# Bias band and identity made on the chip, other load order, more warm-up products, GpSimd's roots earlier

### What does this kernel compute?

```
x:[4,1024,128] f32; W:[128,128], b:[128]; 16 experts of 64 hidden columns, top 2, and a shared one
f = x @ W + b
e = f f^T + clip(|i - j|, 0, 10) * 0.01          # distance bias
x = layernorm(x + softmax(e) @ f)
r = sigmoid(x @ gate_w + gate_b); take the top 2, divide by their sum
y = x + mlp_shared(x) + sum over the two of value * mlp_expert(x)
out = layernorm(x + y)                            # mlp: (silu(x wg) * (x wu)) wd
```

### Which lines change?

The bias band (96 KB) and the identity (64 KB of the constants) are no longer loaded. GpSimd writes column number less row number (`iota`), and VectorE makes the identity and the band from it ahead of its other work. The rows of x are loaded before the remaining constants. TensorE gets an eighth warm-up product ahead of W W^T and one between W W^T and q. GpSimd's first root stands ahead of piece 5 of the expert weights, its second ahead of piece 7, and the product `gated(6)` ahead of the last down-weight split.

```diff
-    N_WARM = 7
+    N_WARM = 8
...
-            sp.dma_start(bias[:, T_BAND:T_BAND + N_BAND], band_d).then_inc(band_in, 16)
+            sp.dma_start(xn[:], xn_d).then_inc(xn_in, 16)
             sp.dma_start(const[:], const_d).then_inc(const_in, 16)
-            sp.dma_start(xn[:], xn_d).then_inc(xn_in, 16)
             sp.dma_start(up_raw[:], up_d).then_inc(up_in, 16)
...
             pool.memset(minus_half[:], -0.5).then_inc(half_ok, 1)
+            pool.iota(steps[:], [[1, BW]], base=-MAX_DISTANCE, channel_multiplier=-1,
+                      allow_small_or_imprecise_dtypes=True).then_inc(steps_ok, 1)
             pool.memset(bias[:, 0:T_BAND], 0.0).then_inc(zero_ok, 1)
-            pool.memset(bias[:, T_BAND + N_BAND:], 0.0).then_inc(zero_ok, 1)
+            pool.memset(bias[:, T_BAND + BW:], 0.0).then_inc(zero_ok, 1)
...
-                pool.tensor_tensor(ident_2[:], ident, ident, ALU.add).then_inc(const_ok, 1)
-                pool.tensor_scalar(centre[:], ident, -1.0 / P, None, ALU.add).then_inc(const_ok, 1)
+                pool.wait_ge(ident_ok, 1)
+                pool.tensor_tensor(ident_2[:], ident[:], ident[:], ALU.add).then_inc(const_ok, 1)
+                pool.tensor_scalar(centre[:], ident[:], -1.0 / P, None, ALU.add).then_inc(const_ok, 1)
...
             split_up(4)
+            root(0)
             split_up(5)
-            root(0)
             split_up(6)
+            root(1)
             split_up(7)
             split_up(8)
-            root(1)
             pool.wait_ge(dn_in, 16)
             split_dn(0)
             split_dn(1)
+            gated(6)
             split_dn(2)
-            gated(6)
             gated(8)
...
             def transpose_p(k, part):
                 if k == 0:
-                    pe.wait_ge(const_in, 16)
+                    pe.wait_ge(ident_ok, 1)
...
             fill(N_WARM, WARM_BANK)
             square_w()
+            fill(1, WARM_BANK)
             project(0)
...
+            def identity_and_band():
+                dve.wait_ge(steps_ok, 1)
+                dve.tensor_scalar(ident[:], steps[:, MAX_DISTANCE:MAX_DISTANCE + P], 0.0, None, ALU.is_equal).then_inc(ident_ok, 1)
+                dve.scalar_tensor_tensor(far[:], steps[:], -1.0, steps[:], ALU.mult, ALU.max).then_inc(far_ok, 1)
+                dve.wait_ge(far_ok, 1)
+                dve.tensor_scalar(far[:], far[:], float(MAX_DISTANCE), None, ALU.min).then_inc(far_ok, 1)
+                dve.wait_ge(far_ok, 2)
+                dve.tensor_scalar(bias[:, T_BAND:T_BAND + BW], far[:], SCALE, -MAX_DISTANCE * SCALE, ALU.mult,
+                                  ALU.add).then_inc(band_ok, 1)
...
                 if k == 0:
                     dve.wait_ge(zero_ok, 2)
-                    dve.wait_ge(band_in, 16)
+                    dve.wait_ge(band_ok, 1)
...
+            identity_and_band()
             keep_a()
```

More of the change, by code:

```diff
@@ L43, in dram @@
         return nc.dram_tensor(name, shape, F32, kind=kind).ap()
-    C_BROW, C_GW, C_GB = P, 2 * P, 2 * P + E
-    N_CONST = 2 * P + 64
-    N_BAND = 192
+    C_BROW, C_GW, C_GB = 0, P, P + E
+    N_CONST = P + 64
     T_BAND = (QT - 1) * P
@@ L52, in build @@
     const_d = dram("const", [P, N_CONST])
-    band_d = dram("band", [P, N_BAND])
     xn_d = dram("xn", [P, KT + 1, P])
@@ L77, in build @@
         W = xn[:, KT, :]
-        ident, b_row = const[:, 0:P], const[:, C_BROW:C_GW]
+        b_row = const[:, C_BROW:C_GW]
         gate_w, gate_b = const[:, C_GW:C_GB], const[:, C_GB:C_GB + E]
+        steps, ident, far = sb("steps", [P, BW]), sb("ident", [P, P]), sb("far", [P, BW])
         ident_2 = sb("ident_2", [P, P], F32R)
@@ L194, in dve_lo @@
             return sum(p in DVE_LO for p in range(q + 1))
-        wt_in, x_in, x_in1, x_in2, band_in, const_in, xn_in, up_in, dn_in, sel_in, out_done = (sem(n) for n in (
-            "wt_in", "x_in", "x_in1", "x_in2", "band_in", "const_in", "xn_in", "up_in", "dn_in", "sel_in", "out_done"))
-        (pool_step, const_ok, up_ok, dn_hi_ok, dn_lo_ok, half_ok, rstd_ok, h_lo_ok, fill_ok, zero_ok, x_lo_ok,
+        wt_in, x_in, x_in1, x_in2, const_in, xn_in, up_in, dn_in, sel_in, out_done = (sem(n) for n in (
+            "wt_in", "x_in", "x_in1", "x_in2", "const_in", "xn_in", "up_in", "dn_in", "sel_in", "out_done"))
+        (pool_step, const_ok, up_ok, dn_hi_ok, dn_lo_ok, half_ok, steps_ok, rstd_ok, h_lo_ok, fill_ok, zero_ok, x_lo_ok,
          xb_ok, su_pool_ok) = (sem(n) for n in (
-            "pool_step", "const_ok", "up_ok", "dn_hi_ok", "dn_lo_ok", "half_ok", "rstd_ok", "h_lo_ok", "fill_ok",
+            "pool_step", "const_ok", "up_ok", "dn_hi_ok", "dn_lo_ok", "half_ok", "steps_ok", "rstd_ok", "h_lo_ok", "fill_ok",
             "zero_ok", "x_lo_ok", "xb_ok", "su_pool_ok"))
@@ L211, in build @@
             "h_hi_ok", "sg_sh_ok", "hs_hi_ok", "sel_ok", "yT_ok", "res_act_ok", "u_ok", "dn_mean_ok", "dn_c_ok", "square_ok", "std2_ok"))
-        (a_ok, xT_lo_ok, q_lo_ok, max_ok, pT_lo_ok, rz_ok, oT_ok, y_ok, stats_ok, aggr_ok, eps_ok, x1_dve_ok, shift_ok, x1T_lo_ok, zb_ok,
+        (ident_ok, far_ok, band_ok, a_ok, xT_lo_ok, q_lo_ok, max_ok, pT_lo_ok, rz_ok, oT_ok, y_ok, stats_ok, aggr_ok, eps_ok, x1_dve_ok, shift_ok, x1T_lo_ok, zb_ok,
          z_ok, z_sq_ok, tiny_ok, safe_ok, z_rcp_ok, sig_1_ok, sig_ok, top_all_ok, top_ok, rest_ok, sum_ok, top_rcp_ok,
@@ L216, in build @@
          rstd2_ok, res_ok) = (sem(n) for n in (
-            "a_ok", "xT_lo_ok", "q_lo_ok", "max_ok", "pT_lo_ok", "rz_ok", "oT_ok", "y_ok", "stats_ok", "aggr_ok", "eps_ok", "x1_dve_ok",
+            "ident_ok", "far_ok", "band_ok", "a_ok", "xT_lo_ok", "q_lo_ok", "max_ok", "pT_lo_ok", "rz_ok", "oT_ok", "y_ok", "stats_ok", "aggr_ok", "eps_ok", "x1_dve_ok",
             "shift_ok", "x1T_lo_ok", "zb_ok", "z_ok", "z_sq_ok", "tiny_ok", "safe_ok", "z_rcp_ok", "sig_1_ok", "sig_ok",
@@ L409, in transpose_p @@
                 if k == 0:
-                    pe.wait_ge(const_in, 16)
+                    pe.wait_ge(ident_ok, 1)
                 pe.wait_ge(max_ok, k + 1)
                 for j in range(TB):
-                    last = pe.transpose(bank(T_BANK[k] + part, j * P, (j + 1) * P), h[:, NB * k + part, j * P:(j + 1) * P], ident)
+                    last = pe.transpose(bank(T_BANK[k] + part, j * P, (j + 1) * P), h[:, NB * k + part, j * P:(j + 1) * P], ident[:])
                 last.then_inc(pT_ps, 1)
@@ L450, in transpose_x1 @@
                 for j in range(HT):
-                    last = pe.transpose(bank(X1_BANK[half], j * P, (j + 1) * P), x1[:, half * HT + j, :], ident)
+                    last = pe.transpose(bank(X1_BANK[half], j * P, (j + 1) * P), x1[:, half * HT + j, :], ident[:])
                 last.then_inc(x1T_ps, 1)
@@ L506, in transpose_gates @@
                     last = pe.transpose(bank(GT_BANK, t * P, (t + 1) * P),
-                                        g_hl[:, t, :, :].rearrange("p g c -> p (g c)").bitcast(F32), ident)
+                                        g_hl[:, t, :, :].rearrange("p g c -> p (g c)").bitcast(F32), ident[:])
                 last.then_inc(gT_ps, 1)
@@ L1092, in constants @@
 def constants(E, I):
-    d = np.abs(np.arange(P)[:, None] + MAX_DISTANCE - np.arange(BW)[None, :]).astype(np.float32)
-    band = np.zeros((P, 192), np.float32)
-    band[:, 0:BW] = np.minimum(d, np.float32(MAX_DISTANCE)) * np.float32(SCALE) - np.float32(MAX_DISTANCE * SCALE)
     expert = 2 * np.arange(E // 2)[:, None] + np.arange(P)[None, :] // I
@@ L1100, in constants @@
     sel = (own[:, None] == (np.arange(2 * E) % E)[None, :, None, None]).astype(np.float32)
-    return np.eye(P, dtype=np.float32), band, np.ascontiguousarray(sel.reshape(P, -1, P))
+    return np.ascontiguousarray(sel.reshape(P, -1, P))
 def kernel(L0_attn_x, L0_attn_W, L0_attn_b, L0_ffn_gate_w, L0_ffn_gate_b, L0_ffn_shared_wg, L0_ffn_shared_wu,
@@ L1113 @@
     OWN = S // 2
-    ident, band, sel = constants(E, I)
+    sel = constants(E, I)
     W, b = np.asarray(L0_attn_W), np.asarray(L0_attn_b)
@@ L1118 @@
     wt[:, 0:P], wt[:, P] = W.T, b
-    const = np.zeros((P, 2 * P + 64), np.float32)
-    const[:, 0:P], const[:, P:2 * P] = ident, b[None]
-    const[:, 2 * P:2 * P + E], const[:, 2 * P + E:2 * P + 2 * E] = np.asarray(L0_ffn_gate_w), np.asarray(L0_ffn_gate_b)[None]
+    const = np.zeros((P, P + 64), np.float32)
+    const[:, 0:P] = b[None]
+    const[:, P:P + E], const[:, P + E:P + 2 * E] = np.asarray(L0_ffn_gate_w), np.asarray(L0_ffn_gate_b)[None]
     def pairs(w):
@@ L1137 @@
         maps.append({
-            "wt": wt, "const": const, "band": band, "xt": np.ascontiguousarray(seq.T),
+            "wt": wt, "const": const, "xt": np.ascontiguousarray(seq.T),
             "xn": np.ascontiguousarray(np.concatenate([seq.reshape(S // P, P, D), W[None]]).transpose(1, 0, 2)),
```

### What did one profiled run look like?

How to read it: one execution, slowest core, us unless ns; L and a number is a source line. 1 busy time by engine, 2 the same in 40 slices (tenths; PEclk the granted TensorE clock), 3 DMA queues, 4 the chain that set the end, 5 groups by cost and what they waited for, 6 DMA issues and landing times.

```text
span 55.5 us, 994 instructions; the slowest of 8 cores (53.3 to 55.5 us)
## 1 busy us (share of the span) xinstructions
PE 49.2 (89%) x307; PEld 40.3 (73%) x307; DVE 35.3 (64%) x101; ACT 33.3 (60%) x77; POOL 29.4 (53%) x52
## 2 busy tenths in 40 slices
PE   4985999999999999999899889999999999999300
PEld 2313857788776999888799679999747888999100
DVE  0002438049879945998495379995969999943720
ACT  1905073005999479990935836885987577972830
POOL 6400000199999999869969992261319891700000
PEclk9999999999999999999999999999999999999999
DMA  0399899998300000000000000000000000000023
GB/s 0 78 303 157 176 295 322 311 308 278 128 6 0 0 0 0 0 12 0 0 0 0 0 6 0 0 6 0 0 0 12 6 0 0 0 0 0 0 80 109
DMA packets 1733, 3.60 MB, mean 65 GB/s; under 512 B 192, under 2 KB 1216, under 8 KB 1600
## 3 DMA queue, kind: packets, MB, share of 16 engines
q1 hardware_dynamic: 1584, 3.47, 21.3%
q10 hardware_dynamic: 144, 0.07, 0.6%
HBM read 3.28 MB, written 0.26 MB: 64 GB/s over the span
## 4 chain that ended last, share of the span: by engine, by line
PE 60%; DVE 10%; ACT 10%; DMA 7%; POOL 4%; issue 4%; DVEq 0%; POOLq 0%; ACTq 0%
DMA wt_sb<-wt 7%; PE ps L413 5%; PE ps L467 5%; ACT h L664 4%; PE ps L468 4%; PE ps L470 4%; PE ps L431 4%; PE ps L381 4%; PE ps L544 3%; PE ps L566 3%; PE ps L554 3%; PE ps L545 2%; POOL hs L329 2%; PE ps L426 2%; DVE scored L869 2%
## 5 line engine op out<-in xcount | busy, mean ns | idle before, releaser
L467 PE MATMUL ps<-x1T_hi,up_hi 128*128 128x256 f32 (+1 forms) x30 | 9.3, 312 | 0.0
L470 PE MATMUL ps<-x1T_lo,up_hi 128*128 128x256 f32 (+1 forms) x30 | 8.9, 296 | 0.0
L468 PE MATMUL ps<-x1T_hi,up_lo 128*128 128x256 f32 (+1 forms) x30 | 8.8, 294 | 0.0
L664 ACT ACTIVATE h<-scored,nmax 128x1024 f32<-128x1024 f32 x4 | 4.6, 1156 | 5.5 <-DVE nmax L869 5.5
L699 ACT ACTIVATE sg<-ps 128x256 f32<-128x256 f32 (+1 forms) x14 | 5.6, 409 | 2.5 <-PE ps L470 2.4
L302 POOL TENSOR_TENSOR up_lo<-up_raw,up_hi 128x256 fp32r<-128x256 f32 (+1 forms) x9 | 6.3, 705 | 0.7
L869 DVE CUSTOM_DVE_ANT_0 scored<-ps,bias 128x1024 f32<-128x1024 f32 x4 | 4.8, 1221 | 2.7 <-PE ps L405 2.4
L467 PEld LDWEIGHTS ps<-x1T_hi,up_hi 128*128 128x128 f32 x30 | 5.7, 189 | 0.4 <-issue 0.2
L287 POOL CAST x_hi<-xn_sb 128x512 fp32r<-128x512 f32 x2 | 1.2, 612 | 8.8 <-DMA xn_sb<-xn 8.8
L470 PEld LDWEIGHTS ps<-x1T_lo,up_hi 128*128 128x128 f32 x30 | 5.6, 188 | 0.2
L468 PEld LDWEIGHTS ps<-x1T_hi,up_lo 128*128 128x128 f32 x30 | 5.7, 189 | 0.0
(11 more groups left out here) (138 smaller groups left out, 127.7 us busy)
## 6 DMA issues: line engine op xcount, KB each, us to landing
up_raw<-up SPq DMA_DIRECT2D x1, 1088.0 KB, 10.6
xn_sb<-xn SPq DMA_DIRECT2D x1, 576.0 KB, 7.7
dn_raw<-dn SPq DMA_DIRECT2D x1, 576.0 KB, 11.5
xT_sb<-xt SPq DMA_DIRECT2D x2, 128.0 KB, 3.5
xT_sb<-xt SPq DMA_DIRECT2D x1, 256.0 KB, 4.0
out<-res SPq DMA_DIRECT2D x2, 128.0 KB, 1.7
const_sb<-const SPq DMA_DIRECT2D x1, 160.0 KB, 5.8
sel_raw<-sel SPq DMA_DIRECT2D x1, 128.0 KB, 11.4
```

Source lines behind the costliest of these rows:

```text
L467: pe.matmul(dst, up_hi[:, u, :], x1T_hi[:, a:e], start=True, stop=False)
L468: pe.matmul(dst, up_lo[:, u, :], x1T_hi[:, a:e], start=False, stop=False)
L470: return pe.matmul(dst, up_hi[:, u, :], x1T_lo[:, a:e], start=False, stop=True)
L664: act.activation(h[:, NB * k:NB * (k + 1), :].rearrange("p n t -> p (n t)"), scored[:, k % 2, :], ACT.Exp, bias=nmax[:, k:k + 1], scale=-1 ...
```

### What were the times without the change?

| | us |
|---|---|
| time, median of 3 runs | 57.4 (56.76 to 58.55) |
| time of the profiled execution | 57.3 |
| its span, slowest core (6) | 55.5 |
| spans of cores 0, 1, 2, 3 | 54.8, 53.5, 55.2, 53.6 |
| spans of cores 4, 5, 6, 7 | 55.1, 53.3, 55.5, 54.4 |
| busy on core 6: TensorE, VectorE, ScalarE, GpSimd | 49.2, 35.3, 33.3, 29.4 |

### What was expected?

The slowest core bounds the time: late cores by score products at 1.2 GHz, cores 0 and 2 by GpSimd. Gains bring them to about 53.5 and 53.6 us, slowest 53.9; plus 1.8 us makes 55.7 us, range 54.9 to 56.8.

### What happened to the run time?

Run time went up by 3.4%.

The changed kernel took 58.9 to 59.4 us (median 59.2) where it was first timed, beside 57.1 us before: a ratio of 1.034, with an interval of 1.018 to 1.050. In a later session it was neither faster nor slower: a ratio of 1.004 (0.999 to 1.010), with a median of 57.5 us over ten executions beside 57.25 us before. Ratios leave out executions that stand well above the fastest of the same kernel. The forecast was 55.7 us.

The account below looks back on a forecast made before the run.

Parts of the forecast that it names:

- the forecast of 53.9 us for the slowest core: Expected span of the slowest of eight cores; with 1.8 us of the profiled execution it gives 55.7 us.
- Warm-up products bring the late cores to 2.4 GHz: Ahead of q on core 6, filling most of 0.49 and 0.48 us gaps gains 2.05 us: 55.5 to about 53.5 us.
- The way to no gain that the prediction told of: W^T lands late on some core, TensorE idles and runs scores at 1.2 GHz; time stays near 57.0 us; within 2%: 0.28.
- The rows come earlier and the first root with them: Cores 0 and 2 wait for GpSimd; earlier rows and root bring them from 55.2 to near 53.6 us.
- The 1.16 us for moving the first root: GpSimd's first root, at 23.52 us, moves ahead of a piece begun at 22.36 us, giving 1.16 us.
- The two terms: On cores 0 and 2: 1.16 us from moving the root, some 0.8 us from 256 KB not loaded ahead of the rows.
- iota and the four VectorE operations are hidden: At the kernel's start, iota and four small VectorE operations fall before W^T lands.
- The gains add up to 53.9 us on the slowest core: Over eight cores: core 6 about 53.5 us, cores 0 and 2 near 53.6 us, slowest expected at 53.9 us.

### Why was the prediction wrong?

**The main cause.** The changed order of GpSimd's list moved its long down-weight split (1.29 us) onto VectorE's gate chain, and VectorE waited it out: its product of 64 columns, z_sq, took 1.29 us instead of 0.24 us. Cores with a full clock grant that ran q at 2.4 GHz ended at 54.9 to 55.2 us instead of some 53.5 us, and that ate the whole gain. Timed side by side, the kernel with the changed order took 1.004 times the time of before; with GpSimd's old order and everything else changed it took 0.972 times, with z_sq back at 0.25 us.

**What made it slower where it was first timed.** There, one to three pairs of cores had a mean grant near 0.85 in all six executions. In the profiled one the grant fell to 0.81 from 12 to 14 us on; those cores ended at 56.7 to 57.1 us, beside 54.9 to 55.2 us for cores 0, 1 and 6. Of the 3.2 us between the forecast of 53.9 us for the slowest core and the 57.1 us measured, 1.3 us already stood on the slowest core of those three (55.2 us), and 1.9 us came with the low grant. Without it core 7, late at the start and at full grant, would still have ended at 56.6 us. In 14 later executions of the same kernel, in two sessions on two chips, no core had a mean clock below 0.95. GpSimd's order can't have set it off by what it does in the same execution, since the lists first differ near 20 us. The warm-up products alone, on the kernel before, did not draw it either, though in another session. Why it came stays open.

**Step by step.**

- *Warm-up products bring the late cores to 2.4 GHz.* Right, for most. On core 6 the last score product of the first rows began at 8.98 us instead of 11.07; without the added products seven of eight cores ran q at 1.2 GHz. The way to no gain that the prediction told of, one core that gets W^T late and keeps the time near 57.0 us, came true too. On core 7 of the first profiled execution W^T came after the warm-up products, TensorE idled 0.23 us, q took 2.04 us, and the core ended at 56.6 us. Even with GpSimd's old order, 12 of 18 executions in three sessions had one or two cores at 54.5 to 55.2 us and took 56.3 to 57.0 us; in the one of these that was profiled, such a core had run q at 1.2 GHz.
- *The rows come earlier and the first root with them.* Right for the rows: they were given 0.8 us and came 2.2 us earlier on core 2, 1.9 us at the median of the eight cores, and not at all on core 1. The 1.16 us for moving the first root, however, were not there to be had any more. With everything changed but GpSimd's order, in the last session, the first root in its old place began within 0.1 us after VectorE had its variances ready on seven of eight cores, and 0.68 us after it on the other. Moved, it began within 0.1 us after them as well. The two terms also come to 53.2 us from 55.2 us, not to the 53.6 us that was stated.
- *iota and the four VectorE operations are hidden.* Right: on core 4 iota took 0.26 us and the band was done at 2.70 us, W^T's product began at 4.18 us.
- *The gains add up to 53.9 us on the slowest core.* This step failed. It took all that stands behind the roots as unchanged. The second root's place was not priced at all: GpSimd works through its list in order, and with the root ahead of pieces 7 and 8 it stands idle for 1.67 us (core 1) until VectorE has the variances, and only then does two pieces and the down-weight splits. On core 1 the long split so begins 4.41 us after the second root instead of 2.11 us, and z_sq begins 4.49 us after it (4.38 us before). Both hang on VectorE's variances, so the start of the kernel does not part them: the collision is there on all eight cores in each of the four profiled executions with this order. TensorE paid 0.80 + 0.44 us on core 1.
- *The granted clock stays.* Not said, but assumed: the 53.9 us stand on matmuls at the full grant. Where it fell to 0.81, TensorE was busy for 35.2 of the 36 us from 14 to 50 us, and the core was bound by it.

**The wait itself.** z_sq reads two operands from SBUF while GpSimd's split reads SBUF too. The Trainium skill, page "SBUF — State Buffer", section "Who interferes with whom", says that a VectorE instruction with two SBUF inputs contends with a GpSimd instruction that reads SBUF, as its second input comes through a shared read interface, that the sharing is an exclusive lock, and that the order of issue decides who is blocked. The trace agrees: z_sq, begun 0.08 us after the split, took 1.29 us beside it and 0.24 us without it, and ended with the split to within 0.1 us. The same section of the Trainium skill says that copies and operations with a scalar can contend as well; here these took 0.58 instead of 0.22 us and 0.53 instead of 0.19 us beside GpSimd's work.

**Is it the collision, or the order in some other way?** With one piece of 1.15 us put ahead of the second root, where GpSimd only waited, the first root and the gated product of piece 6 stayed in their changed places. z_sq fell to 0.23 us, TensorE's two idle stretches went, and the six cores that ran q at 2.4 GHz ended at 53.3 to 54.1 us, beside 54.5 to 55.2 us for the changed kernel in the same session. That prices the collision at about a microsecond. With the whole old order the cores ended at 53.1 to 53.7 us in that session, so some 0.3 us more (an estimate from these spans) lies in the rest of the order; in what part of it was not tried.

### What carries over to other kernels?

Where an engine runs one list in order, a wait moved earlier in it holds back all that stands behind; ask what the work behind will then run beside, above all GpSimd's long operations beside VectorE's short ones on a critical chain. Fill a known wait with a piece that fits into it rather than leave it empty: here one 1.15 us piece put into a 1.67 us wait was free and cleared the collision, while two pieces made the root late. When two changes serve the same wait, ask what the first leaves for the second: the earlier rows alone had brought the first root to where VectorE set its start. And read the granted clock of each core before explaining a time.

### What did the runs show that was not expected?

- A VectorE product of 64 columns took 1.29 us instead of 0.24 us because of a GpSimd operation beside it, and it ended with that operation to within 0.1 us.
- With the second root alone put back, TensorE paused for 0.78 to 0.88 us on all eight cores, and on cores 2 and 6 the granted clock fell to half some 2 us later; the other six kept it. What made the two differ is not shown.
